# Part of the expert tiles' table made before routing ends, first tiles started inside the graph loop

## The chip, the cores and the metric

One program on one core of a Trainium2 chip. The metric is the device time in microseconds (us) of one execution. Below, PE is TensorE, DVE is VectorE, ACT is ScalarE, POOL is GpSimd and SP is SyncE, whose queue here only starts transfers.

## The reference

A layer on x (16 graphs of 512 nodes, 256 channels): a graph attention block and then a mixture-of-experts block, each behind a layer norm and added to its input. Cut to what matters:

```python
def _L0_gnn_ref(x, W, a, beta, mask):
    h = jnp.einsum('bnc,cf->bnf', x, W)
    s1 = jnp.einsum('bnf,f->bn', h, a1)
    s2 = jnp.einsum('bnf,f->bn', h, a2)
    e = jax.nn.leaky_relu(s1[:, :, None] + s2[:, None, :], negative_slope=0.2)
    att = jax.nn.softmax(e * mask[None, :, :], axis=2)
    return jax.nn.elu(jnp.einsum('bij,bjf->bif', att, h) + beta * h)

def _L0_ffn_ref(x, Wg, bg, W1, b1, W2, b2):
    logits = jnp.einsum('bsd,de->bse', x, Wg) + bg
    topk_vals, topk_idx = jax.lax.top_k(logits, 2)
    topk_w = jax.nn.softmax(topk_vals, axis=-1)
    # 8 experts; hidden size 512, gated
    h = jnp.einsum('bsd,edf->bsef', x, W1) + b1
    a, g = jnp.split(h, 2, axis=-1)
    expert_out = jnp.einsum('bsef,efd->bsed', jax.nn.silu(a) * g, W2) + b2
    return jnp.einsum('bse,bsed->bsd', weights_per_expert, expert_out)

x = x + _L0_gnn_ref(_layernorm(x), ...)
x = x + _L0_ffn_ref(_layernorm(x), ...)
```

The kernel computes only the two experts that each of the 8192 tokens chooses, so 16384 token rows in all.

## The kernel before

**Graph phase.** `graph_steps` runs 20 steps on every engine. In step i an engine does its part for up to five graphs at once, one in each stage: `G[0]` is graph i (project x), `G[1]` is i-1 and `G[2]` is i-2 (scores, softmax, attention), `G[3]` is i-3 (second layer norm, transposes) and `G[4]` is i-4 (gate, top 2, routing). The first six and the last steps are unrolled, the middle runs as a loop. Inside a step the order on each engine is written out by hand, in a function `step`; engines meet through semaphores. The last steps are called late here: there `G[1]` is empty. Step 17 routes graph 13 and normalises graph 14, step 18 routes graph 14, and step 19 does nothing but route graph 15.

**Routing of a graph.** PE makes the logits (`gate`). DVE finds the two largest, makes one-hots, and their sum `m16` (`chosen`). PE multiplies it with a triangle and adds the counts so far, `macc` (`ranks`), which gives each row its place behind the rows of earlier graphs. DVE turns that into row numbers and adds the graph's counts to `macc` (`ranked`, `slots`), and POOL sends the normalised rows of the graph to their places in the DRAM tensor `expert_rows`, one region per expert, with 8 indirect transfers (`scatter`). POOL's step is: `rstd2` of `G[3]`, `scaled_h`, `rstd1` of the next graph, then the 8 scatters of `G[4]`. DVE's `shift2` (the tile `nm`) waits for `rstd2`, and ACT's `normalise_x1` waits for `shift2`.

**Between the phases.** PE multiplies `macc` with ones (the counts of all experts). From them DVE makes a table of 71 tiles, 256 rows each: `tabe` is the expert of a tile and `tabr` its first row. A region's last tile is filled up with pad rows, 8 writes from SP, at places given by the counts. Then SP waits for the pads, all scatters and all stores of x1.

**Expert phase.** Tile t has buffers t mod 2. SP loads its rows by a transposing transfer into `xsT` (and their weights and token numbers into `xm`). On PE, `hidden(t)` is 4 blocks (FA) of 12 matmuls, each 6 for one half of the gated pair; `results(t)` is 24 matmuls. ACT makes `sil` and `ah`, DVE makes `act` and `al` from each block, then the row weights. PE runs `hidden(t+1)`, `results(t)`, and so on, always one tile ahead. ACT and DVE scale `ys`, and POOL adds it to the output by an indirect transfer with accumulation, two per tile (`add`). The adds of a tile start when those of the tile before have landed. SP's `next_rows(t)` loads tile t+2 once `hidden(t)` is through.

## Time and profile before

| what | before |
|---|---|
| median of 3 runs | 943.13 us (940.57, 943.13, 943.2) |
| profiled execution, its time | 940.29 us |
| its span in the profile | 938.5 us |
| PE busy | 843.6 us, 90% of the span |
| DVE, ACT, POOL busy | 665.0, 553.9, 441.5 us |
| PE's granted clock, mean | 0.968 |

The span is what the profile covers, from the first instruction to the last; the execution's time is 1.8 us longer. Busy shares are means over two phases with different limits, so each phase has to be read by itself. Clock 1.00 is 2.4 GHz, clock 0.50 is 1.2 GHz. A row of the timeline gives start, duration, engine, line, instruction, tiles and the count of instructions merged in it; in brackets stands the idle time of the engine before it and what ended that.

### The profile page before, as it was taken

The page shows a single profiled execution, that of the slowest core. Times are in us where ns is not written, and L with a number is a line of the kernel's source. Part 1 is how long each engine was busy: PE and PEld are TensorE (multiplying, and loading weights), DVE is VectorE, ACT ScalarE, POOL GpSimd, SP SyncE. Part 2 cuts the span into 40 slices and gives each one's busy share as a digit, 9 for nine tenths or more (in the row PEclk, how much of TensorE's full clock was granted, in tenths as well). Part 3 has the DMA queues.
Part 4 walks back from the last instruction along what each step waited for, and adds up shares of the span by engine and source line. Part 5 has one row for each costly group of instructions (what it writes and reads, how often), then busy time and mean ns, then how long its engine had stood idle before and what let it go on. Part 6 is the DMA issues. An engine that isn't in the chain of part 4 may idle for free. (4 is left out here: it accounts for less than half of the span.)

```text
span 938.5 us, 28402 instructions
## 1 busy us (share of the span) xinstructions
PE 843.6 (90%) x6798; PEld 746.2 (80%) x6799; DVE 665.0 (71%) x2358; ACT 553.9 (59%) x1179; POOL 441.5 (47%) x373
## 2 busy tenths in 40 slices
PE   4687799899899644999999999999999999999994
PEld 2566688788788533888888888888888888888883
DVE  5899899899898852666666666666666666666663
ACT  4788787787787621555555555555555555555552
POOL 4222577777777762233333333333333333334334
PEclk9899999999999956999999999999999999999998
DMA  8832544344343335454445454445444445454542
GB/s 295 335 113 102 213 164 149 122 165 158 124 147 142 114 121 147 59 68 68 68 68 68 68 68 68 68 68 68 67 68 65 70 63 69 63 74 62 70 62 34
DMA packets 137967, 98.03 MB, mean 104 GB/s; under 512 B 101136, under 2 KB 123984, under 8 KB 137808
## 3 DMA queue, kind: packets, MB, share of 16 engines
q1 hardware_dynamic: 110928, 61.75, 24.8%
q0 software_dynamic: 26592, 35.67, 21.8%
q10 hardware_dynamic: 416, 0.26, 0.1%
q8 instruction: 12, 0.20, 0.1%
q14 instruction: 19, 0.16, 0.1%
HBM read 32.33 MB, written 46.70 MB: 84 GB/s over the span
## 5 line engine op out<-in xcount | busy, mean ns | idle before, releaser
L612 POOL DMA_INDIRECT out_dram<-ys,tok x142 | 221.3, 1559 | 354.0 <-DVE ys L1396 319.0
L806 PE MATMUL bank<-xsT,w1h 128*128 128x256 f16 x2272 | 342.5, 274 | 17.4 <-DMA xsT<-expert_rows 17.4
L1011 ACT ACTIVATE sil<-bank,b1T 128x256 f32<-128x256 f32 x284 | 134.7, 474 | 216.0 <-PE bank L806 182.5
L806 PEld LDWEIGHTS bank<-xsT,w1h 128*128 x2272 | 223.0, 98 | 43.9 <-issue 17.4
L1364 DVE SCALAR_TENSOR_TENSOR act<-bank,b1S,sil 128x256 f32<-128x256 f32 x284 | 137.2, 484 | 147.6 <-ACT sil L1011 134.2
L806 PE MATMUL bank<-xsT,w1l 128*128 128x256 f16 x1136 | 217.6, 273 | 0.0
L597 POOL DMA_INDIRECT expert_rows<-xn,slot x128 | 144.6, 1129 | 50.9 <-issue 45.6
L819 PE MATMUL bank<-w2h,ah 128*128 x568 | 154.8, 273 | 0.0
L819 PE MATMUL bank<-w2l,ah 128*128 x568 | 154.8, 273 | 0.0
L819 PE MATMUL bank<-w2h,al 128*128 x568 | 154.8, 273 | 0.0
L1023 ACT ACTIVATE ah<-act 128x256 f16<-128x256 f32 x284 | 116.8, 411 | 28.2 <-DVE act L1364 27.0
L727 PE MATMUL bank<-hs,pT 128*128 128x257 f32 x512 | 124.0, 385 | 6.6 <-DVE zb L1229 6.3
L1386 DVE SCALAR_TENSOR_TENSOR al<-act,ah 128x256 f16<-128x256 f32 x284 | 118.5, 417 | 11.1 <-ACT ah L1023 8.6
L806 PEld LDWEIGHTS bank<-xsT,w1l 128*128 x1136 | 111.5, 98 | 13.2
L727 PEld LDWEIGHTS bank<-hs,pT 128*128 128x128 f32 x512 | 93.3, 190 | 21.0 <-issue 7.1
L1032 ACT ACTIVATE ys<-bank,wout 128x256 f32<-128x256 f32 x142 | 66.2, 466 | 40.5 <-PE bank L819 40.5
L695 PE MATMUL bank<-wxc,xT 128*128 128x258 f32 x256 | 66.3, 403 | 26.1 <-ACT hs L936 19.0
L695 PEld LDWEIGHTS bank<-wxc,xT 128*128 128x128 f32 x256 | 47.4, 198 | 37.5 <-ACT hs L936 14.7
L1396 DVE SCALAR_TENSOR_TENSOR ys<-b2b,wrow,ys 128x256 f32<-128x256 f32 x142 | 62.6, 481 | 10.2 <-issue 6.8
L819 PEld LDWEIGHTS bank<-w2h,ah 128*128 128x128 f16 x568 | 55.6, 98 | 6.5
L819 PEld LDWEIGHTS bank<-w2l,ah 128*128 128x128 f16 x568 | 55.6, 98 | 6.4
L819 PEld LDWEIGHTS bank<-w2h,al 128*128 128x128 f16 x568 | 55.6, 98 | 6.4
(135 smaller groups left out, 1056.7 us busy)
## 6 DMA issues: line engine op xcount, KB each, us to landing
xt<-in_x_dram SPq DMA_DIRECT2D x16, 512.0 KB, 4.8
xr<-in_x_dram SPq DMA_DIRECT2D x16, 512.0 KB, 3.3
out_dram<-xr SPq DMA_DIRECT2D x16, 512.0 KB
w1h<-in_L_ffn_W_dram SPq DMA_DIRECT2D x7, 512.0 KB, 8.1
w1l<-in_L_ffn_W_dram SPq DMA_DIRECT2D x7, 512.0 KB, 6.2
expert_rows<-pad SPq DMA_DIRECT2D x9, 260.0 KB, 2.3
out_dram<-ys,tok POOLq DMA_INDIRECT x142, 3.9
expert_rows<-xn,slot POOLq DMA_INDIRECT x128
```

Of the source, the lines that this page charges most:

```text
L597: pool.indirect_dma_start(out=rows_d, out_offset=bass.IndirectOffsetOnAxis(ap=slot[s][:, i:i + 1], axis=0), in_=xn2[s][:, i % NI, :], in_o ...
L612: pool.indirect_dma_start(out=acc_d, out_offset=bass.IndirectOffsetOnAxis(ap=tok[s][:, j:j + 1], axis=0), in_=ys[s][:, j, :], in_offset=No ...
L695: i_ = pe.matmul(bank[3 + n % 2][:, 0:C + 2], xT[:, k, n * P:(n + 1) * P], wxc[:, k, :], start=(k == 0), stop=(k == KC - 1))
L727: i_ = pe.matmul(bank[7][:, 0:C + 1], pT[i % 2][:, j, :], hs[s][:, j, 2:C + 3], start=(j == 0), stop=(j == NI - 1))
L806: i_ = pe.matmul(o, w[:, e * KC + k, f:f + P], xsT[s][:, h * KC + k, :], start=(n_ == 0), stop=(n_ == 3 * KC - 1))
L819: i_ = pe.matmul(bank[y_bank(s, j)][:, 0:C], a[s][:, k, j * P:(j + 1) * P], w[:, e * KF + k, :], start=(n_ == 0), stop=(n_ == 3 * KF - 1))
L1011: act_(sil[m % 2][:, :], bank[2 + m][:, 0:T], ACT.Silu, bias=b1T[:, bass.ds(e * MT + m, 1)], scale=1.0 / (SX * SW)).then_inc(sil_done, 1)
L1023: act_(ah[s][:, m, :], act[m % 2][:, :], ACT.Copy, scale=SA / (SX * SW)).then_inc(ah_done, 1)
L1032: act_(ys[s][:, j, :], bank[y_bank(s, j)][:, 0:C], ACT.Identity, scale=wout[s][:, j:j + 1]).then_inc(yb_done, 1)
L1364: ve.scalar_tensor_tensor(act[m % 2][:, :], bank[2 + m][:, T:2 * T], b1S[:, bass.ds(e * MT + FA + m, 1)], sil[m % 2][:, :], ALU.add, ALU.m ...
L1386: ve.scalar_tensor_tensor(al[s][:, m, :], act[m % 2][:, :], SA / (SX * SW), ah[s][:, m, :], ALU.mult, ALU.subtract).then_inc(al_done, 1)
L1396: ve.scalar_tensor_tensor(ys[s][:, j, :], b2b[:, bass.ds(e, 1), :][:, 0, :], wrow[s][:, j:j + 1], ys[s][:, j, :], ALU.mult, ALU.add).then_ ...
```

## The change

Four things.

1. **Two tables instead of one.** In step 17, which routes graph 13, `macc` holds the counts of graphs 0 to 12 (`BA` is 13). PE multiplies these with ones there, and DVE makes from them a table of the first 45 tiles (`NA`): only full tiles of those 13 graphs (`full_tiles`, in four pieces in DVE's step). The bias columns are also made there (`bias_rows` on PE, `bias_columns` on DVE). The other 26 tiles come from a table made after DVE's `result(1, 1)` and `result(2, 0)` (`rest_tiles`).
2. **Tile 0 in the graph loop.** SP loads tiles 0 and 1 as soon as the first table is there. Half of `hidden(0)` runs on PE in step 19, between the gate of graph 15 and its ranks (`HA` is 15); the other half follows the loop. The final counts are multiplied behind `hidden(1)`. The 8 pad writes and the waits for the last scatters stand beside the first tiles and before tile 44's load. The loops over tiles on SP, PE and ACT are split in two, with the wait for the second table between.
3. **The end.** `hidden(70)` is cut in half, with `results(69)` between; ACT and DVE do `result(69)` inside tile 70.
4. **Order inside the graph step.** On ACT `plus_s1`, `probs_t`, `gap_exp`, `exp_z` and the weight conversions change places; on DVE `negate`, the late `slots` (now behind `shift2`) and one weight conversion do. The gates of graphs 14 and 15 use another PSUM bank.

SP's part (the lines that leave are the waits and loads in their old place):

```diff
+    BA = B - 3
+    HA, HB = B - 1, None
+    NA = 2 * BA * N // T - (E - 1)
+    NB = NT - NA
+    HALF = (NA - 3) // 2
...
-            sp.wait_ge(table, 1)
-            for e in range(E):
-                c_e = sp.value_load(cnti[0:1, e:e + 1], min_val=0, max_val=TOK)
-                sp.dma_start(tile_of(rows_d[bass.ds(c_e + e * R, T), :]), pad[:, :, :]).then_inc(zdone, 16)
...
                 return sp.value_load(tabr[0:1, bass.ds(t, 1)], min_val=0, max_val=E * R)
 
-            sp.wait_ge(table, 3)
-            first_rows = [first_row(t) for t in range(2)]
-            sp.wait_ge(zdone, 16 * (E + 2))
-
-            for s in range(2):
-                sp.wait_ge(scattered[s], 16 * 2 * NI * (B // 2))
-                sp.wait_ge(x1_out[s], 16 * (B // 2))
-
...
+            sp.wait_ge(tab_full, 1)
+            first_rows = [first_row(t) for t in range(2)]
+            for s in range(2):
+
+                sp.wait_ge(scattered[s], 16 * 2 * NI * ((BA + 1 - s) // 2))
+            for s in range(2):
+                load_rows(first_rows[s], s)
+                load_meta(first_rows[s], s)
+            next_rows(0, 0)
+            sp.wait_ge(counted, 1)
+            pads(range(0, 3))
+            next_rows(1, 1)
+            pads(range(3, 6))
+            next_rows(2, 0)
```

...and further down, before the second half of its loop:

```diff
+            sp.wait_ge(tab_rest, 1)
+            sp.wait_ge(zdone, 16 * (E + 2))
+            for s in range(2):
+                sp.wait_ge(scattered[s], 16 * 2 * NI * (B // 2))
+                sp.wait_ge(x1_out[s], 16 * (B // 2))
```

PE, the graph step, the first tiles and the end:

```diff
+                if routed(G, HA):
+                    first_hidden(range(FA // 2))
                 if G[0]:
...
+                    bias_rows()
+                if G[4] and late(G):
+                    ranks(G[4], rank_ps[1] if routed(G, BA) else rank_ps[0])
                 if G[0]:
                     project(G[0], 1)
...
+            def hidden(t, s, e, blocks=range(FA)):
+
+                if 0 in blocks:
+                    pe.wait_ge(xs_in[s], 16 * ((t - s) // 2 + 1) if isinstance(t, int) else t * 8 + (16 - 8 * s))
+                for m in blocks:
                     wait(pe, act_done, FA * t - FA + m + 1 if not isinstance(t, int) or t > 0 else 0)
                     for half in range(2):
                         o = bank[2 + m][:, half * T:(half + 1) * T]
...
+            def first_hidden(blocks):
+
+                if 0 in blocks:
+                    pe.wait_ge(wlo_done, 2 * NCH)
+                    pe.wait_ge(tab_full, 1)
+                hidden(0, 0, expert(0), blocks)
+
+            def bias_rows():
+
+                pe.wait_ge(a_done, NI * B)
+                pe.transpose(bank[2][:, 0:E * MT], b1n[:, :], idf[0:E * MT, 0:E * MT]).then_inc(b1t_ps, 1)
+
...
+                if ps is rank_ps[1]:
+
+                    pe.matmul(bank[4][:, 2 * NI * E:2 * NI * E + E], ones16[:, :], macc[:, :], start=True, stop=True)
+                if ps is rank_ps[0]:
...
+            if HA is None:
+                first_hidden(range(FA // 2))
+            if HB is None:
+                first_hidden(range(FA // 2, FA))
             hidden(1, 1, expert(1))
+
+            pe.wait_ge(macc_done, B)
+            pe.matmul(bank[1][:, 0:E], ones16[:, :], macc[:, :], start=True, stop=True).then_inc(cnt_ps, 1)
...
             hidden(2, 0, expert(2))
             results(1, 1, expert(1))
-            with pe.Fori(1, (NT - 3) // 2) as j:
+
...
             t = NT - 3
             hidden(t + 1, 1, expert(t + 1))
             results(t, 0, expert(t))
-            hidden(t + 2, 0, expert(t + 2))
+            hidden(t + 2, 0, expert(t + 2), range(FA // 2))
             results(t + 1, 1, expert(t + 1))
+            hidden(t + 2, 0, expert(t + 2), range(FA // 2, FA))
             results(t + 2, 0, expert(t + 2))
```

ACT's step, its core (the other moves are alike):

```diff
-                if m := tile_at(G, 0, 2):
-                    probs_t(*m)
                 if G[1]:
                     plus_s1(G[1], 1)
...
                     weights_high(u)
+                if m := tile_at(G, 0, 2):
+                    probs_t(*m)
                 if m := tile_at(G, 0, 1):
...
+                    plus_s1(G[1], 2)
                 if G[0]:
                     evict_xT(*G[0])
-                if G[1]:
-                    plus_s1(G[1], 2)
                 if m := tile_at(G, 1, 1):
...
                     probs_t(*m)
-                for u in weight_units(G)[1:2]:
-                    weights_high(u)
                 if G[1]:
                     plus_s1(G[1], 3)
-                for u in weight_units(G)[2:3]:
-                    weights_high(u)
+                if G[4]:
+                    gap_exp(*G[4])
...
-                if m := tile_at(G, 3, 1):
-                    probs(*m)
+                if G[2]:
+                    exp_z(*G[2])
                 for u in weight_units(G)[3:4]:
                     weights_high(u)
                 if G[0]:
+                    evict_h(*G[0], 2)
+                if G[0]:
                     evict_h(*G[0], 3)
-                if G[2]:
-                    exp_z(*G[2])
+                if m := tile_at(G, 3, 1):
+                    probs(*m)
                 if m := tile_at(G, 3, 2):
                     probs_t(*m)
                 if G[0]:
```

DVE's step and the two tables:

```diff
@@ -1116,20 +1185,24 @@
                     attended(*m)
                 if G[4]:
                     chosen(G[4])
+                if routed(G, BA):
+                    bias_columns()
+                if G[4] and late(G):
+                    ranked(G[4], rank_ps[1] if routed(G, BA) else rank_ps[0])
+                if routed(G, BA):
+                    full_tiles(0)
                 if G[1]:
                     scores(G[1], 2)
-                if G[4] and late(G):
-                    ranked(G[4], rank_ps[1])
-                if G[4] and late(G):
-                    slots(G[4])
                 if G[3]:
                     shift2(*G[3])
                 for u in weight_units(G)[1:2]:
...
+                if G[4] and late(G):
+                    slots(G[4])
+                if G[1]:
+                    negate(G[1], 2)
                 if next_graph(G):
                     moments1(*next_graph(G))
-                if G[1]:
-                    negate(G[1], 2)
                 if G[1]:
                     leaky(G[1], 3)
                 if next_graph(G):
...
                     attended(*m)
+                if routed(G, BA):
+                    full_tiles(1)
                 if G[4] and not late(G):
                     slots(G[4])
+                if routed(G, BA):
+                    full_tiles(2)
+                if routed(G, BA):
+                    full_tiles(3)
                 if G[1]:
...
+            def bias_columns():
+
+                ve.wait_ge(b1t_ps, 1)
+                ve.tensor_copy(b1T[:, :], bank[2][:, 0:E * MT]).then_inc(b1t_sb, 1)
+                ve.tensor_scalar(b1S[:, :], bank[2][:, 0:E * MT], SX * SW, None, ALU.mult).then_inc(b1t_sb, 1)
+                ve.wait_ge(b1t_sb, 2)
+
+            def full_tiles(part):
+
+                t = slice(0, NA)
+                if part == 0:
+                    ve.wait_ge(rank_done, BA + 1)
+                    ve.memset(one8[:, :], 1.0)
+                    ve.memset(done_[:, E:E + 1], 0.0)
+                    then(ve.tensor_copy(cntp[:, :], bank[4][:, 2 * NI * E:2 * NI * E + E]))
+                    then(ve.tensor_scalar(nti[:, :], cntp[:, :], T.bit_length() - 1, None, ALU.logical_shift_right))
+                    then(ve.tensor_copy(nfull[:, :], nti[:, :]))
+                if part == 1:
+                    then(ve.tensor_tensor_scan(ends[:, :], one8[:, :], nfull[:, :], 0.0, ALU.mult, ALU.add))
+                    then(ve.tensor_tensor(ge[:, :, :], s_io[:, t].unsqueeze(2).broadcast_to((P, NA, E)), ends[:, :].unsqueeze(1).broadcast_to((P, NA, E)), ALU.is_ge))
+                if part == 2:
+                    ve.tensor_reduce(ex[:, t], ge[:, :, :], AX, ALU.add)
+                    then(ve.tensor_tensor(gn[:, :, :], ge[:, :, :], nfull[:, :].unsqueeze(1).broadcast_to((P, NA, E)), ALU.mult))
+                if part == 3:
+                    then(ve.tensor_reduce(stt[:, t], gn[:, :, :], AX, ALU.add))
+                    ve.tensor_scalar(tabe[:, t], ex[:, t], float(E - 1), None, ALU.min)
+                    then(ve.tensor_tensor(srow[:, t], s_io[:, t], stt[:, t], ALU.subtract))
+                    then(ve.tensor_scalar(srow[:, t], srow[:, t], float(T), None, ALU.mult))
+                    ve.scalar_tensor_tensor(tabr[:, t], ex[:, t], float(R), srow[:, t], ALU.mult, ALU.add).then_inc(tab_full, 1)
+
+            def count():
+
+                ve.wait_ge(cnt_ps, 1)
+                then(ve.tensor_copy(cnt[:, :], bank[1][:, 0:E]))
+                ve.tensor_copy(cnti[:, :], cnt[:, :]).then_inc(counted, 1)
+
```

```diff
@@ -1396,19 +1515,23 @@
                     ve.scalar_tensor_tensor(ys[s][:, j, :], b2b[:, bass.ds(e, 1), :][:, 0, :], wrow[s][:, j:j + 1], ys[s][:, j, :], ALU.mult, ALU.add).then_inc(y_sb, 1)
 
             tile(0, 0)
+            count()
             tile(1, 1)
             result(0, 0)
             tile(2, 0)
             result(1, 1)
+            rest_tiles(0)
             tile(3, 1)
             result(2, 0)
+            rest_tiles(1)
+            rest_tiles(2)
+            ve.wait_ge(tab_rest, 1)
             with ve.Fori(2, (NT - 1) // 2) as j:
                 tile(2 * j, 0)
                 result(2 * j - 1, 1)
                 tile(2 * j + 1, 1)
                 result(2 * j, 0)
-            tile(NT - 1, 0)
-            result(NT - 2, 1)
+            tile(NT - 1, 0, between=True)
             result(NT - 1, 0)
 
```

**The order on PE at the end of the graph steps.** These are PE's rows from the gate of graph 15 on, `bank<-wg,x2T`; `m_118` with `tri` and `ones` are the ranks, `b1n` the bias, the last `macc` the counts. Before:

```order
L752 MATMUL bank<-wg,x2T 128x8 x8
L771 MATMUL bank<-m_118,tri 128x32
L773 MATMUL bank<-m_118,ones_60 128x24
L773 MATMUL bank<-m_118,ones_60 128x16
L773 MATMUL bank<-m_118,ones_60 128x8
L775 MATMUL bank<-macc,ones_60 128x32
L788 MATMUL bank<-idf,b1n 128x64
L791 MATMUL bank<-macc,ones_60 128x8
L825 TENSOR_LOAD tabe
L825 ISA x2
L806 ISA
L806 MATMUL bank<-xsT_140,w1h 128x256
```

In the changed kernel, from the same gate on (`L813` are the transposes before it):

```order
L813 MATMUL bank<-idf,xn2f 128x128 x8
L826 MATMUL bank<-wg,x2T 128x8 x8
L732 TENSOR_LOAD tabe
L732 ISA x2
L726 ISA
L726 MATMUL bank<-xsT_141,w1h 128x256
L726 ISA
L726 MATMUL bank<-xsT_141,w1h 128x256 x3
```

and, after four half blocks of that kind, the ranks, which are `m_135` here:

```order
L726 MATMUL bank<-xsT_141,w1l 128x256
L848 MATMUL bank<-m_135,tri 128x32
L850 MATMUL bank<-m_135,ones_60 128x24
L850 MATMUL bank<-m_135,ones_60 128x16
L850 MATMUL bank<-m_135,ones_60 128x8
L852 MATMUL bank<-macc,ones_60 128x32
L732 TENSOR_LOAD tabe
```

Half of tile 0's first product now stands between the gate and the ranks of graph 15, and the bias and the counts are gone from there.

**The order on DVE in step 17.** From `m16` of graph 13 on: `slot` is its row numbers, `nm` is `shift2` of graph 14, `xr<-zb,xr` is `residual` of graph 15. Before:

```order
L1282 TENSOR_TENSOR m_118<-oh 128x32
L1289 TENSOR_REDUCE msum<-m_118 128x8
L1294 TENSOR_TENSOR rk<-oh,bank 128x64
L1302 TENSOR_REDUCE rkr<-rk 128x8
L1304 TENSOR_TENSOR macc<-macc,msum 128x8
L1305 COPY xn_85<-toki 128x4
L1306 COPY xn_85<-ixf 128x4
L1310 SCALAR_TENSOR_TENSOR slot_123<-ixf,rkr 128x8
L1173 SCALAR_TENSOR_TENSOR nm_109<-mv_103,rs_108 128x4
L1226 RECIPROCAL rinv<-bank 128x1
L1229 SCALAR_TENSOR_TENSOR zb_90<-bank,rinv,zb_90 128x256
L1159 SCALAR_TENSOR_TENSOR xr_82<-zb_90,xr_82 128x1024
```

In the changed kernel, first the piece around `nm`:

```order
L1245 COPY b1T<-bank 128x64
L1246 TENSOR_SCALAR b1S<-bank 128x64
L1439 TENSOR_REDUCE msum<-m_135 128x8
L1444 TENSOR_TENSOR rk<-oh,bank 128x64
L1254 MEMSET one_71 128x8
L1255 MEMSET done__69 128x1
L1256 CAST cntp<-bank 128x8
L1257 TENSOR_SCALAR nti<-cntp 128x8
L1258 CAST nfull<-nti 128x8
L1323 SCALAR_TENSOR_TENSOR nm_126<-mv_120,rs_125 128x4
L1452 TENSOR_REDUCE rkr<-rk 128x8
```

and then the piece before `residual`:

```order
L1260 SCALAR_TENSOR_TENSOR ends<-one_71,nfull 128x8
L1261 TENSOR_TENSOR ge<-s_io,ends 128x360
L1263 TENSOR_REDUCE ex<-ge 128x45
L1264 TENSOR_TENSOR gn<-ge,nfull 128x360
L1266 TENSOR_REDUCE stt<-gn 128x45
L1267 TENSOR_SCALAR tabe<-ex 128x45
L1268 TENSOR_TENSOR srow<-s_io,stt 128x45
L1269 TENSOR_SCALAR srow<-srow 128x45
L1270 SCALAR_TENSOR_TENSOR tabr<-ex,srow 128x45
L1309 SCALAR_TENSOR_TENSOR xr_99<-zb_107,xr_99 128x1024
```

The table's work and the bias columns are new between `m16` and `residual`, and `slot` of graph 13 comes behind `nm` of graph 14.

## Rows read from the trace of the kernel before

**Rows 1.** Busy us of the engines (count), clock, DMA share, in two stretches

```profile
350.00:360.00 10.00, 0.00 (x0) 0.00 (x0) 3.60 (x10) 0.00 (x0) 7.61 (x8) 0.50 0.85 306
420.00:500.00 80.00, 80.00 (x735) 71.71 (x734) 51.30 (x175) 41.87 (x101) 31.08 (x20) 1.00 0.48 68
```

**Rows 2.** Timeline of PE, from graph 15's gate to tile 1

```profile
340.82 3.58 PE L752 MATMUL bank<-wg,x2T 128*128 128x8 f32 x16 [0.69 <-ACT x2T L949]
346.61 0.21 PE L771 MATMUL bank<-m,tri 128*128 128x32 bf16 x1 [2.20 <-DVE m L1282]
...
365.12 1.03 PE L806 MATMUL bank<-xsT,w1h 128*128 128x256 f16 x4 [17.36 <-DMA xsT<-expert_rows]
...
368.93 0.92 PE L806 MATMUL bank<-xsT,w1h 128*128 128x256 f16 x4
...
372.53 0.60 PE L806 MATMUL bank<-xsT,w1h 128*128 128x256 f16 x4
...
380.39 0.60 PE L806 MATMUL bank<-xsT,w1h 128*128 128x256 f16 x4
```

**Rows 3.** Timeline of SP's queue between the phases

```profile
329.01 0.34 SPq L446 DMA_DIRECT2D out_dram<-xr  x1
349.16 9.01 SPq L464 DMA_DIRECT2D expert_rows<-pad  x8
361.71 1.34 SPq L477 DMA_TRANSPOSE xsT<-expert_rows  x1
```

**Rows 4.** The tile xsT: from issue to landing, all 71 loads

```profile
DMA to landing us min/median/max: 3.2/4.2/4.7
```

**Rows 5.** Timeline of DVE, two rows of a middle graph step

```profile
237.32 0.16 DVE L1173 SCALAR_TENSOR_TENSOR nm<-mv,rs 128x4 f32<-128x4 f32 x1 [1.21 <-POOL rs L587]
...
240.94 0.16 DVE L1310 SCALAR_TENSOR_TENSOR slot<-ixf,rkr 128x8 int32<-128x8 f32 x1
```

**Rows 6.** Timeline of POOL, the same step: first scatter, end of rstd2

```profile
241.93 1.88 POOL L597 DMA_INDIRECT expert_rows<-xn,slot  x1 [0.54 <-issue]
...
253.99 1.04 POOL L587 TENSOR_TENSOR rs<-ve,halfs 128x4 f32<-128x4 f32 x1
```

**Rows 7.** Waits from 110 to 300 us: us in total, times, longest

```profile
DVE nm L1173 <- POOL rs L587: 14.3, 11, 2.3
```

**Rows 8.** Timeline of DVE in steps 17 and 18, rows with idle time

```profile
323.23 0.16 DVE L1173 SCALAR_TENSOR_TENSOR nm<-mv,rs 128x4 f32<-128x4 f32 x1 [1.88 <-POOL rs L587]
...
326.62 1.23 DVE L1199 TENSOR_TENSOR xn<-xn2f,xn 128x1024 f16<-128x1024 f32 x1 [1.30 <-ACT xn L942]
...
332.27 0.19 DVE L1244 SCALAR_TENSOR_TENSOR lg<-bank,bgb 128x32 f32<-128x32 f32 x1 [1.85 <-PE bank L752]
```

**Rows 9.** Timeline of DVE, the table and the bias columns

```profile
347.79 0.17 DVE L1331 COPY cnt<-bank 128x8 f32<-128x8 f32 x1
...
349.13 0.75 DVE L1340 TENSOR_TENSOR ge<-s_io,ends 128x568 f32<-128x568 f32 x1
...
353.56 0.23 DVE L1351 COPY b1T<-bank 128x64 f32<-128x64 f32 x1
```

**Rows 10.** Timeline of PE, results of tiles 69 and 70

```profile
920.11 0.27 PE L819 MATMUL bank<-w2h,ah 128*128 x1
...
922.73 0.27 PE L819 MATMUL bank<-w2h,ah 128*128 x1
```

**Rows 11.** Timeline of DVE, last al and first ys of tile 70

```profile
922.06 0.43 DVE L1386 SCALAR_TENSOR_TENSOR al<-act,ah 128x256 f16<-128x256 f32 x1
...
924.99 0.48 DVE L1396 SCALAR_TENSOR_TENSOR ys<-b2b,wrow,ys 128x256 f32<-128x256 f32 x1 [0.23 <-ACT ys L1032]
```

**Rows 12.** Timeline of POOL, the last adds (tile 69's second, tile 70's two)

```profile
927.21 1.55 POOL L612 DMA_INDIRECT out_dram<-ys,tok  x1 [0.30 <-issue]
931.66 1.55 POOL L612 DMA_INDIRECT out_dram<-ys,tok  x1 [2.90 <-issue]
933.52 1.55 POOL L612 DMA_INDIRECT out_dram<-ys,tok  x1 [0.30 <-issue]
```

221 lines of the change are left out of this document (124 added, 97 removed).

## The prediction

> **What bounds the kernel now.** I read first the busy time by stretches. In the expert phase PE is busy 80.00 of 80 us at full clock while DVE is busy 51 and ACT 42 [rows 1]: PE is the bound, and a tile costs 380.39 - 372.53 = 7.86 us of it [rows 2]. Nothing in the change takes a matmul away there. Between the phases there is the opposite, a stretch of 10 us in which PE does nothing and the transfers are busy at 0.85 [rows 1]. The timeline of PE gives its length: the gate of graph 15 starts at 340.82 and lasts 3.58, so it ends at 344.40; the ranks follow at 346.61; the first expert matmul starts at 365.12, after 17.36 us idle, when the load of its rows lands [rows 2]. The timeline of SP says what that load stood behind: the pads from 349.16 for 9.01 us, then the wait for the last scatters, and only at 361.71 the transposing load [rows 3]. Third comes the graph phase. DVE is nearly full there, but its one idle place in each step is before `nm`, 1.21 us, until POOL's `rs` [rows 5]; there are 11 such waits between 110 and 300 us, 14.3 us in total [rows 7]. So POOL closes the loop: `nm` at 237.32, `slot` at 240.94 to 241.10 [rows 5], the first of 8 scatters at 241.93, and `rs` for the next `nm` from 253.99 to 255.03 [rows 6]. That is 17.7 us a step. Last comes the tail: PE is through 2.6 us after 922.73 [rows 10], but the last add starts at 933.52, since tile 70's first add waits for tile 69's second one to land: 931.66 against 927.21 [rows 12].
>
> **The first tile inside step 19.** It needs three things by the end of the gate: the table, its rows, and a free PE.
>
> *The table on DVE.* The old table and bias start at 347.79 and 353.56 [rows 9]. That is 5.8 us for the 15 instructions of the table. The new one drops three copies and small ones (0.17 each, 0.5 in all) and adds two memsets. Its four large instructions have 360 elements instead of 568. At 0.75 us for 568 [rows 9] they cost between 0.48 (in proportion) and 0.75 (if it were all fixed); I take 0.53, which saves 0.9. The two bias copies cost 0.4 (0.23 for the first). Sum: 5.8 - 0.5 - 0.9 + 0.1 = 4.5, less 0.2 for waits that now have other work in them, plus 0.4: about 4.7 us, with 4.2 and 5.6 as ends. What hides it: DVE's idle places in steps 17 and 18, which are 1.88 before `nm`, 1.30 before `xn` and 1.85 before `lg`, together 5.03 us [rows 8]. The first can't be filled wholly. The bias and the first piece of the table (1.4 us) go into it, but 0.6 us of `slots` leave it to stand behind `nm`. Behind `nm` 3.3 + 0.6 = 3.9 us of work is left for the 3.15 of the other two. So the logits of graph 14, and with them the moments, `rs` and `nm` of graph 15, are 0.7 us late. POOL agrees: `slot` of graph 13 moves behind `nm` at 323.23, so its scatters start some 1.3 us later, and they end just when the late moments come. The gate of graph 15 then ends at 345.1.
>
> *The rows.* `tabr` is ready at about 328. SP's next item ahead is the store of x1 for graph 15, at 329.01 before [rows 3]. It waits for DVE's x1, which now is late by the table (3.9 - 1.3 = 2.6 us), so it leaves at about 331.7. Then the load starts at about 332.2, and with 4.2 us, at most 4.7, to landing [rows 4] the rows are in by 337. PE wants them at 345.1. That cover is 8 us.
>
> *PE.* `hidden(0)` took 372.53 - 365.12 = 7.41 us, with 3.81 of them before the clock came up at 368.93 [rows 2]. I take the same 7.41, since the clock is low at the gate too (16 matmuls in 3.58 us). If the work of the gate lets the clock come up at once, 1.9 us less. Between the halves stand graph 15's ranks, 5 small matmuls, 0.4 us. Their input is ready 346.61 - 344.40 = 2.2 us after the gate, and the first half of `hidden(0)` takes between 2.6 and 4.5, so PE does not wait; `slots` of graph 15 is late by up to 2.3, and queued behind it on DVE is `act` of tile 0. That is wanted by `hidden(1)` only. So `hidden(0)` ends at 345.1 + 7.4 + 0.4 = 352.9 instead of 372.53: **19.6 us less**.
>
> **What stood between, now beside the tiles.** Scatters of graph 15 run until about 362 on POOL, whose first add wants it at about 365. The count on PE (one matmul) is behind `hidden(1)`; DVE waits for it before `act` of tile 1, which costs DVE its lead, but `hidden(2)` comes only after `results(0)`, 2.62 us later [rows 10], and DVE then needs about 4.5 us for four blocks against PE's 7.86 a tile. The 26 tile table is about 4.5 us of DVE in three places, and a tile leaves DVE 7.86 x (1 - 51.30/80) = 2.8 us free [rows 1]: two tiles take it up, and PE is a tile ahead. SP is the narrow place. The three pads before tile 3's load need the count, at 358.1 + 1.4, and 9.01/8 = 1.13 us each [rows 3], so they end at 362.9; the load starts then and lands by 362.9 + 4.2 = 367.1, with 4.7 by 367.6. PE wants it at 352.9 + 2 x 7.86 = 368.6, behind `hidden` and `results` of two tiles. That is one microsecond of cover; I count 0, with 0 and 3 as ends (a pad and a load in each other's way). A rule of the Trainium skill, DMA: Bandwidth & Descriptors, section on queues, rings and completion order, speaks against this: a DMA engine takes the descriptors of one queue in their order, so the load's share would stand behind what is left of three pads. By it the sum would be 1 to 2 us less, an estimate; no row here has a load right behind a pad.
>
> **The end.** With `hidden(70)` halved, `results(69)` comes 2.62 us sooner, and `results(70)` has to wait for the last `al`, which before was done at 922.49 [rows 11], 2.4 us after `hidden(70)` ended at 920.11 [rows 10]. So tile 70's `ys`, at 924.99 to 925.47 before [rows 11], ends at 927.9, and its first add can start 0.9 later, at 928.8. Tile 69's second add was at 927.21; its matmuls are 2.6 us earlier, and its `ys` no longer stands behind all of tile 70 on ACT and DVE, which I put at 1.4 more, so it leaves at about 923.2, at worst 924.6. 931.66 - 927.21 = 4.45 us later the next may go: 927.7, at worst 929.0. The later of this and 928.8 decides. The last add starts 1.86 after 928.8, at 930.7, instead of 933.52 [rows 12]: **2.9 us less**. PE's own wait of 2.4 us costs nothing, since POOL ends last.
>
> **The order inside the graph steps.** On ACT `exp_z` (1024 elements in one instruction; one of that size takes DVE 1.23 us [rows 8]) goes ahead of two evictions. It can make PE's spread of s2 late by 0.5 to 1.2 us. It is hidden by DVE's 1.21 before `nm` [rows 5], and between `nm` and `slot` on DVE stands the same work as before. So POOL's loop of 17.7 us stays: 0, with -2 and +2 over the phase as ends (first steps, where weights are converted, included).
>
> **Sum.** 19.6 + 2.9 = 22.5 us, against the profiled execution's own 940.29: 917.8. The median shown is 2.8 above that execution, so its successor may be measured between 917.8 and 920.6. I say 919.
>
> **Rivals.**
> *A load or a pad late in the first tiles.* For it: 0.85 of the transfers busy when pads and scatters met [rows 1], and one microsecond of cover. Against it: scatters are nearly done when the pads start. It would give 2 to 6 us back: 921 to 925. Chance 0.15.
> *The graph steps get shorter.* For it: 14.3 us of waits for POOL [rows 7]. Against it: the loop through POOL has the same work. If each of 11 steps gave 0.4 us, and the clock came up at once (1.9), 912. Chance 0.12.
> *Tile 0 is not ready and the change does not do what it says.* Then PE stands inside step 19 with graph 15's ranks queued behind. It needs the load 8 us late; a load 14 us late would leave only 5 us of gain in this place, 933. Chance 0.04.
> *Slower.* `exp_z` ahead of the evictions makes DVE late before `nm` in every step. The first 1.21 us are free; to eat 22.5 us over 15 steps it must be 1.21 + 1.5 = 2.7 us late in each. The largest item moved is 1.2. At 3.5 us late: 15 x 2.3 - 22.5 = 12 slower, 952. Chance 0.03.
>
> **The numbers.** Forecast 0.66, rivals 0.15, 0.12, 0.04, 0.03. The range from 913 to 924 takes in most of the first two rivals, and the ends of the unknown prices (1.9 for the clock, 3 for the pads, 2 for the steps). 0.3% of this kernel is 2.8 us, about what a measurement can tell from no change: faster 0.96, same 0.01, slower 0.03.
>
> **What would show it.** PE's idle time before the first matmul of `xsT` is under 1 us instead of 17.36, and that matmul starts at about 345; the first matmul of tile 1 comes at 352.9; PE has no wait for `xsT` in tiles 2 and 3; `nm` in the middle steps is still 17.7 us apart; PE waits once, 2.4 us, for `al` near the end, and the last add starts 2.8 after tile 70's `ys`. I am wrong if a wait for a transfer of several us stands in the first tiles, if the steps' period changes by 0.3 us or more, or if the first half of `hidden(0)` stands waiting and holds up the ranks.

## The result, and the profile after

The changed kernel takes 924.88 us (median of 4, 924.24 to 925.61) beside 942.12 of the kernel before on the same chip: ratio 0.982 [0.981, 0.984]. That is 17 us faster, where 22.5 was forecast by spans; in time the forecast was 919 (913 to 924), and 924.88 lies 0.9 us past the range's upper end. Its profiled execution took 924.24 with a span of 922.3, 16.2 less than before. A second set of the same kernel, `after_again`, has 925.86, ratio 0.983 [0.981, 0.986].

The stretches, as in [rows 1] (busy us of PE, PEld, DVE, ACT, POOL with counts, clock, DMA share, GB/s):

```profile
350.00:360.00 10.00, 10.00 (x86) 8.40 (x85) 5.73 (x27) 5.66 (x13) 6.79 (x7) 0.88 0.40 121
380.00:400.00 20.00, 18.71 (x172) 16.51 (x170) 14.71 (x54) 9.26 (x24) 7.07 (x5) 1.00 0.51 77
420.00:500.00 80.00, 80.00 (x735) 71.70 (x734) 52.23 (x179) 42.35 (x103) 31.08 (x20) 1.00 0.53 70
```

The hole at 350 to 360 is filled; from 420 on PE is as full as before. A new hole is at 380 to 400: 18.71 of 20.

PE's timeline, for [rows 2]:

```profile
345.11 3.58 PE L826 MATMUL bank<-wg,x2T 128*128 128x8 f32 x16 [0.69 <-ACT x2T L1010]
...
348.54 1.01 PE L726 MATMUL bank<-xsT,w1h 128*128 128x256 f16 x4
...
352.33 0.69 PE L726 MATMUL bank<-xsT,w1h 128*128 128x256 f16 x4
...
353.07 0.18 PE L848 MATMUL bank<-m,tri 128*128 128x32 bf16 x1
...
355.82 0.62 PE L726 MATMUL bank<-xsT,w1h 128*128 128x256 f16 x4
...
388.75 0.64 PE L726 MATMUL bank<-xsT,w1h 128*128 128x256 f16 x4 [1.28 <-DVE act L1483]
```

`hidden(0)` starts with no idle time behind the gate, the clock comes up 3.8 us later, the ranks follow at 353.07, and tile 1 starts at 355.82. Before, tile 1 started at 372.53: 16.7 us are gained of the 19.6 forecast here. At 388.75, the first block of `hidden(5)`, PE waits for `act` of tile 4.

SP's queue, for [rows 3], and the landing of xsT, for [rows 4]:

```profile
332.84 0.34 SPq L469 DMA_DIRECT2D out_dram<-xr  x1
335.22 1.35 SPq L488 DMA_TRANSPOSE xsT<-expert_rows  x1
...
362.65 2.98 SPq L504 DMA_DIRECT2D expert_rows<-pad  x3
366.56 1.91 SPq L488 DMA_TRANSPOSE xsT<-expert_rows  x1
```

```profile
DMA to landing us min/median/max: 3.2/4.1/5.0
```

No transfer made PE wait. The load of tile 0 landed 5.0 us after 335.22, 8 us before PE wanted it. The load of tile 3, behind three pads, landed 3.9 us after 366.56, and PE wanted it at 371.59: one microsecond of cover, as forecast, with both 3 us later. 3.9 is no more than the median of 4.1. So the rule quoted from the Trainium skill, DMA: Bandwidth & Descriptors, section on queues, rings and completion order, costs nothing here; but it had little to act on, since the last packets of the three pads ended at 366.98 and the load's first ones started after 367.5.

DVE and POOL in steps 17 and 18, for [rows 8], with the operation of 1024 elements beside each long scatter:

```profile
325.15 0.16 DVE L1323 SCALAR_TENSOR_TENSOR nm<-mv,rs 128x4 f32<-128x4 f32 x1 [1.94 <-POOL rs L624]
...
326.44 0.53 DVE L1261 TENSOR_TENSOR ge<-s_io,ends 128x360 f32<-128x360 f32 x1
...
329.32 1.22 DVE L1309 SCALAR_TENSOR_TENSOR xr<-zb,xr 128x1024 f32<-128x1024 f32 x1
...
331.60 1.22 DVE L1329 SCALAR_TENSOR_TENSOR xr<-ez,xr 128x1024 f32<-128x1024 f32 x1
...
334.19 0.19 DVE L1394 SCALAR_TENSOR_TENSOR lg<-bank,bgb 128x32 f32<-128x32 f32 x1
...
340.13 0.16 DVE L1323 SCALAR_TENSOR_TENSOR nm<-mv,rs 128x4 f32<-128x4 f32 x1 [2.79 <-POOL rs L624]
```

```profile
326.55 1.36 POOL L634 DMA_INDIRECT expert_rows<-xn,slot  x1 [1.49 <-DVE slot L1460]
...
329.48 1.89 POOL L634 DMA_INDIRECT expert_rows<-xn,slot  x1 [0.30 <-issue]
331.68 1.97 POOL L634 DMA_INDIRECT expert_rows<-xn,slot  x1 [0.30 <-issue]
...
339.06 1.04 POOL L624 TENSOR_TENSOR rs<-ve,halfs 128x4 f32<-128x4 f32 x1
```

The table's `ge` is 0.53 us for its 360 elements, as forecast from [rows 9], and the logits no longer wait. But `nm` of graph 15, at 335.85 before, comes at 340.13, and now waits 2.79 us for POOL. Two scatters took 1.9 us instead of 0.96; each began inside an operation of 1024 elements and ended 0.83 us after that did. The first took 1.36, and began inside `ge`.

The middle steps' waits, for [rows 5 to 7], add up to about the same as before (110 to 300 us):

```profile
DVE nm L1323 <- POOL rs L624: 14.4, 10, 3.5
```

The tail, for [rows 10 to 12], PE, POOL and DVE:

```profile
910.10 0.28 PE L872 MATMUL bank<-w2h,ah 128*128 x1 [2.38 <-DVE al L1505]
```

```profile
904.13 1.56 POOL L649 DMA_INDIRECT out_dram<-ys,tok  x1 [0.30 <-issue]
908.97 1.55 POOL L649 DMA_INDIRECT out_dram<-ys,tok  x1 [3.28 <-DMA out_dram<-ys,tok]
910.82 1.56 POOL L649 DMA_INDIRECT out_dram<-ys,tok  x1 [0.30 <-issue]
915.16 1.55 POOL L649 DMA_INDIRECT out_dram<-ys,tok  x1 [2.78 <-DMA out_dram<-ys,tok]
917.02 1.55 POOL L649 DMA_INDIRECT out_dram<-ys,tok  x1 [0.31 <-issue]
```

```profile
904.59 0.48 DVE L1515 SCALAR_TENSOR_TENSOR ys<-b2b,wrow,ys 128x256 f32<-128x256 f32 x1 [0.26 <-ACT ys L1095]
...
912.38 0.48 DVE L1515 SCALAR_TENSOR_TENSOR ys<-b2b,wrow,ys 128x256 f32<-128x256 f32 x1 [1.12 <-ACT ys L1095]
```

The first `ys` of tile 69 ends at 905.07, but its first add starts at 908.97, when the adds of tile 68 have landed. From the start of `hidden(70)` to the last add it is 917.02 - 899.69 = 17.3 us, before 933.52 - 914.87 = 18.6. The ten profiles that end like this one have 17.2 to 17.9, mean 17.6, and the four that end like the kernel before 18.5 to 18.7.

### The profile page after: what moved, and what is told of

It reads as the page before. It is cut to its first block, busy times and chain, and to the rows that moved or that the text cites. A ratio compares the mean times of both kernels' runs of the same rounds, so it can differ in the third digit from the quotient of the medians.

```text
span 922.3 us, 28423 instructions
## 1 busy us (share of the span) xinstructions
PE 845.0 (92%) x6799; PEld 746.1 (81%) x6800; DVE 667.0 (72%) x2376; ACT 551.6 (60%) x1179; POOL 443.2 (48%) x373
## 4 chain that ended last, share of the span: by engine, by line
PE 62%; POOL 14%; issue 9%; DVE 7%; ACT 3%; DMA 2%; SPq 2%; DVEq 1%; POOLq 0%; ACTq 0%
PE bank L726 38%; PE bank L872 18%; POOL expert_rows L634 11%; PE bank L801 2%; PE bank L769 2%; DVE st L1127 1%; POOL rs L624 1%; DMA w2h<-in_L_ffn_W_dram 1%; PE bank L826 1%; DMA out_dram<-ys,tok 1%; ACT xn2f L1019 1%; POOL rs L565 1%; DVE at_s L1355 1%; DVE em L1367 1%; SPq L434 1%
## 5 line engine op out<-in xcount | busy, mean ns | idle before, releaser
L634 POOL DMA_INDIRECT expert_rows<-xn,slot x128 | 147.2, 1150 | 55.3 <-issue 46.9
L769 PE MATMUL bank<-wxc,xT 128*128 128x258 f32 x256 | 69.1, 416 | 29.4 <-ACT hs L997 20.5
L769 PEld LDWEIGHTS bank<-wxc,xT 128*128 128x128 f32 x256 | 49.5, 206 | 41.8 <-ACT hs L997 13.1
```

The source lines that it names most:

```text
L634: pool.indirect_dma_start(out=rows_d, out_offset=bass.IndirectOffsetOnAxis(ap=slot[s][:, i:i + 1], axis=0), in_=xn2[s][:, i % NI, :], in_o ...
L769: i_ = pe.matmul(bank[3 + n % 2][:, 0:C + 2], xT[:, k, n * P:(n + 1) * P], wxc[:, k, :], start=(k == 0), stop=(k == KC - 1))
```

## The experiments

In the graph phase, executions of the same code differ by some microseconds from step 2 on, and keep that distance. So stages are compared by their own lengths: from `nm` of graph 14 to `nm` of graph 15 (14.98 in the changed kernel, and again in `uncut`, `add68`, `act_old`, `after_again`; 12.62 before), and so on. The times of whole runs tell less: those of every single edit of the changed kernel, 923.6 to 926.2 us, have ratios whose intervals overlap the changed kernel's.

### The order inside the graph steps

`nm` of graph 4 is 1.9 us later after than before (150.10 against 148.17), with the same 1.21 us wait and the same period behind it. `act_old` takes ScalarE's order of before; `dve_old` that of VectorE:

```diff
+                if G[1]:
+                    negate(G[1], 1)
                 if G[4]:
                     choices(G[4])
                 for u in weight_units(G)[0:1]:
                     weights_low(u)
-                if G[1]:
-                    negate(G[1], 1)
```

(and `negate` 2 and the last `weights_low`, beside `residual`, likewise). What the next two texts call graph 3 at 150.1 and 148.2 is graph 4.

> The changed kernel, with the order of ScalarE's operations inside a graph step put back to that of before; VectorE's order, the table in two parts and everything after stay as changed. In the changed kernel nm of graph 3 to 13 comes 1.9 us later than before (150.1 against 148.2, 308.9 against 307.0), all of it lost by 132 us. Theory A: exp_z ahead of two evictions is what costs it in the steps that also convert weights. Then nm is back at 148.2 and 307.0, and the time falls by 1.9, to 923.0. Theory B: VectorE's order costs it: nm stays at 150.1, time 924.9. Theory C: neither order does, the 1 MB loads near 95 us and what they delay are a matter of chance: nm moves by some other amount, up or down, and not by 1.9.

> The changed kernel, with the places of weights_low, negate and residual on VectorE put back to those of before; ScalarE's order, the late slots and the tables stay as changed. Theory A (ScalarE's order costs the 1.9 us of the first steps): nm of graph 3 stays at 150.1, time 924.9. Theory B (VectorE's order costs it): nm of graph 3 at 148.2, time 923.0. Theory C (chance in the first steps' loads): nm by another amount off.

Measured: `act_old` 925.51, ratio 0.984 [0.982, 0.985]; `dve_old` 923.63, 0.981 [0.980, 0.983]. `nm` of graph 4 at 150.75 and 149.79. Neither was back at 148.2, and `uncut`, below, with the changed order untouched, had 148.62. So one profile of each decides nothing here, and more were made.

> The kernel before, with the changed kernel's order inside a graph step on ScalarE and VectorE (weights, negate, residual, exp_z, evictions), and nothing else of the change. Theory A (the order costs about 2 us in the steps that convert weights): nm of graph 4 later than before by 2, near 150.2 where nine executions of kernels with the changed first steps have 148.6 to 152.1, mean 150.6; time 2 more. Theory B (chance in those steps, and the one profiled execution of before was an early one): within 1 us of a second profile of before; time within 0.1% of before.

> The kernel before once more, for a second profile of it. Theory A (the order of the changed kernel costs 2 us in the first steps): nm of graph 4 at 148.2 plus or minus 0.5. Theory B (chance): anywhere between 148 and 152. Time: that of before.

`before_orders`: 942.46 (12 runs), ratio to before 1.002 [1.001, 1.003]. `before_again`: 941.10 (12 runs), 1.000 [0.999, 1.001]. Their profiles, `before_again` first (timeline of DVE, `nm` of graph 4):

```profile
150.66 0.16 DVE L1173 SCALAR_TENSOR_TENSOR nm<-mv,rs 128x4 f32<-128x4 f32 x1 [1.21 <-POOL rs L587]
```

```profile
148.72 0.16 DVE L1173 SCALAR_TENSOR_TENSOR nm<-mv,rs 128x4 f32<-128x4 f32 x1 [1.21 <-POOL rs L587]
```

The kernel before, once more, is 2.5 us later there than in its first profile. The profile on which the forecast rests was an early one. `before_orders`, with the new order, came earlier than `before_again`, against both theories, and its time lies between theirs.

> The changed kernel once more. Theory A (what differs in the first steps is chance from one execution to the next): nm of graph 4 anywhere in 148.6 to 152.1, and not again at 150.1 to the tenth; from nm of graph 14 to nm of graph 15 14.98 again, since that part has shown the same in five kernels. Theory B (the 1.9 us are fixed by the program): nm of graph 4 at 150.1. Time 0.982 of before.

> The changed kernel with both orders inside the graph steps put back, ScalarE's and VectorE's (weights, negate, residual); tables, late slots and tail as changed. Theory A (the orders together cost what the kernel before lost by them, 0.2%, 1.4 to 2.1 us): time 1.4 to 2.1 less than that of after_again. Theory B (they cost nothing; the 0.2% was the luck of the draw over 12 runs): the same within 1 us.

`after_again`: `nm` of graph 4 at 151.36, not at 150.10. `orders_old`: 148.08, and 923.55 us, 0.981 [0.979, 0.983], 2.3 less than `after_again`, the intervals overlapping. Counted from `nm` of graph 0 to that of graph 4, twelve profiles with the new orders have 79.9 to 82.6, mean 81.7, and four with the old ones 79.1, 79.1, 80.9 and 81.8, mean 80.2. The two timed pairs say 1.4 and 2.3 us, the profiles 1.4. So an estimate of what the orders cost is 1.4 to 2.3 us (only the interval of `before_orders`, 0.1 to 0.3%, leaves out no change), and chance moves one execution by as much again. This is not shown beyond doubt: `joined2`, below, has the old orders and gained nothing by them. Which of the two engines' orders it is stays open, as does what the first scatter waits for: it starts anywhere from 99.4 to 103.0 us.

### VectorE and POOL in steps 17 and 18

`table_later`, on VectorE (and the three pieces taken out of step 17):

```diff
+                if routed(G, BA + 1):
+                    full_tiles(1)
+                    full_tiles(2)
+                    full_tiles(3)
                 if G[3]:
                     shift2(*G[3])
```

> The changed kernel, with the three larger pieces of the first table (3.1 us of VectorE) moved from step 17 into step 18, ahead of nm of graph 15, where VectorE waited 2.79 us. Theory A: the table makes nm of graph 15 late only through POOL: it pushes three operations of 1024 elements onto the third and fourth scatter of graph 13, which took 1.89 and 1.97 instead of 0.96. Then the 8 scatters, which still start at 326.5, take 10.4 instead of 12.15, and nm comes 1.8 earlier, at 338.3; time 923.1. Theory B: VectorE's lateness itself is the price: nm 3.1 earlier, 337.0, time 921.8. Theory C: the scatters are long for another reason and stay at 12.1: nm at 340.1, time 924.9. In all three the rows of tile 0 land by 342.5, ahead of the gate's end at 347.

Measured 926.19, 0.984 [0.983, 0.986]; from `nm` to `nm` 15.20, no better. None of the three theories held.

```profile
328.63 2.05 POOL L634 DMA_INDIRECT expert_rows<-xn,slot  x1 [1.49 <-DVE slot L1458]
330.99 1.70 POOL L634 DMA_INDIRECT expert_rows<-xn,slot  x1 [0.30 <-issue]
...
340.63 1.42 POOL L624 TENSOR_TENSOR rs<-ve,halfs 128x4 f32<-128x4 f32 x1
```

```profile
328.52 1.23 DVE L1307 SCALAR_TENSOR_TENSOR xr<-zb,xr 128x1024 f32<-128x1024 f32 x1
...
330.63 1.23 DVE L1347 TENSOR_TENSOR xn<-xn2f,xn 128x1024 f16<-128x1024 f32 x1 [0.88 <-ACT xn L1003]
...
342.31 0.21 DVE L1268 SCALAR_TENSOR_TENSOR tabr<-ex,srow 128x45 int32<-128x45 f32 x1
342.43 0.16 DVE L1321 SCALAR_TENSOR_TENSOR nm<-mv,rs 128x4 f32<-128x4 f32 x1
```

Counted from `nm` of graph 14 (327.23 here) the operations of 1024 elements come 2.9 us earlier, and two of them meet the first two scatters instead of the third and fourth: 2.05 and 1.70 us, 11.6 for the eight instead of 12.15. `rs` took 1.42 instead of 1.04. And the table now stood itself between `rs`, done at 342.05, and `nm`.

`slots_first`:

```diff
+                if G[4] and late(G):
+                    slots(G[4])
                 if G[3]:
                     shift2(*G[3])
                 for u in weight_units(G)[1:2]:
                     weights_low(u)
-                if G[4] and late(G):
-                    slots(G[4])
```

> The changed kernel with one move undone: slots of the late steps stand ahead of nm again, the table stays where it is. Counted from nm of graph 14, which moves by a microsecond or two from one execution to the next with all that follows: scatters of graph 13 started 1.40 us after it and took 12.15, nm of graph 15 came 14.98 after it. Theory A (POOL's scatters bound nm of graph 15, and a scatter that begins while VectorE runs an operation of 1024 elements is held until that ends): the scatters start 0.16 after nm, the fifth one alone begins inside such an operation, and nm of graph 15 comes 12.7 to 13.7 after nm of graph 14. Theory B (only the start moves): 13.7. Theory C (VectorE's own work bounds it): 15.0 or more. Time 1.2 to 2.4 less than the changed kernel's by A.

Measured 924.12, 0.982 [0.981, 0.984]; 13.48 from `nm` to `nm`, 1.5 less.

```profile
326.44 1.07 POOL L634 DMA_INDIRECT expert_rows<-xn,slot  x1 [0.20 <-issue]
...
330.34 1.89 POOL L634 DMA_INDIRECT expert_rows<-xn,slot  x1 [0.30 <-issue]
332.54 1.96 POOL L634 DMA_INDIRECT expert_rows<-xn,slot  x1 [0.30 <-issue]
```

The scatters start 0.17 after `nm` (326.27), as expected. Two and not one were held, at 1.89 and 1.96. C is out; this length does not separate A from B. The ends of the held scatters do (last section). So `slots` behind `nm` costs 1.5 of the 2.36 us: 1.23 by the later start, and 0.3 since the first scatter no longer begins inside `ge` (1.07 instead of 1.36).

`rs_first`, on POOL (and these two taken out of step 17):

```diff
                 if G[3]:
                     rstd2(*G[3])
+                if routed(G, BA + 1):
+                    scatter(BA // 2, BA % 2, 6)
+                    scatter(BA // 2, BA % 2, 7)
```

> The changed kernel; on POOL the last two scatters of graph 13 stand behind rstd2 of graph 15 instead of ahead of it. Theory A (POOL bounds nm of graph 15): its mv was ready 2.8 us before rs started, the sixth scatter ends 2.6 us before the eighth, so nm comes 12.4 after nm of graph 14 instead of 14.98, and the time falls by 2.5. Theory B (VectorE's own lateness through the table bounds it, and POOL only shows it): 14.5 to 15.0, time as the changed kernel's.

`nm` comes 12.48 after `nm`, as A said. Yet the time is 925.47, 0.983 [0.982, 0.985]. Of the 2.5 us gained, 2.0 were given back two operations later (`nm` to `hidden(0)` takes 10.43 instead of 8.41), in ACT's and PE's timeline:

```profile
343.12 1.06 ACT L1006 ACTIVATE xn<-xn2f 128x1024 f16<-128x1024 f32 x1 [2.64 <-DMA expert_rows<-xn,slot]
```

```profile
345.20 3.58 PE L829 MATMUL bank<-wg,x2T 128*128 128x8 f32 x16 [2.71 <-ACT x2T L1013]
```

ACT's `rows_high` of graph 15 writes the buffer that the last scatters of graph 13 read, so it now waits 2.64 us for them to land, and the evictions of x2T, which the gate needs, stand behind it.

### VectorE in the first tiles

PE waited 0.73 to 1.74 us at `hidden(5)` in all eleven profiles that keep the second table's places. `rest_later` spreads the three pieces over tiles 2, 3 and 4; `rest_far`:

```diff
-            rest_tiles(0)
...
-            rest_tiles(1)
-            rest_tiles(2)
+            for t in range(4, 10):
+                tile(t, t % 2)
+                result(t - 1, 1 - t % 2)
+                if t % 2:
+                    rest_tiles((t - 5) // 2)
```

> The changed kernel; on VectorE the three pieces of the second table stand ahead of tiles 3's, 4's and 5's turns one by one (the last piece behind result of tile 3) instead of two of them in one place, and the loop starts at tile 6. Theory A (3.9 us of table work in one place, with VectorE only about a tile's slack ahead, makes act of tile 4 late): PE's wait of 1.3 to 1.7 us at the second block of tile 4 is gone or under 0.3, and hidden(4) to hidden(5) takes 7.9 us instead of 9.3 to 9.8; time 1.4 less than the changed kernel's. Theory B (the wait is VectorE entering its loop, 1.40 us in which it waited for nothing): the wait moves to tile 6 and stays as long.

> The changed kernel; on VectorE the three pieces of the second table stand behind the turns of tiles 5, 7 and 9, and the loop starts at tile 10. Theory A (VectorE is some 4 us late from tile 0 on, catches up by under 3 us a tile, and the table comes on top before it has): with the pieces after it has caught up, no wait of PE over 0.3 us in tiles 0 to 12; time 1.4 less than the changed kernel's. Theory B (each piece, with the 0.9 to 1.4 us in which VectorE stands idle behind it, is too much anywhere): PE waits 0.5 us or more at one of hidden(7), (9), (11).

`rest_later`: 923.71, 0.982 [0.980, 0.984]; the wait moved to `hidden(6)` (and not to a second block of a tile: it is always the first block, which needs the bank that `act` of the tile before empties):

```profile
394.50 0.66 PE L726 MATMUL bank<-xsT,w1h 128*128 128x256 f16 x4 [0.80 <-DVE act L1483]
```

`rest_far`: 923.64, 0.981 [0.979, 0.983], and no wait: `hidden(2)` to `hidden(7)` takes 39.3 us, five times 7.86, where the changed kernel has 40.8. Theory A holds: the table's pieces and the entry of the loop are all still there, and cost nothing once VectorE has caught up. In the changed kernel VectorE is late from tile 0 on:

```profile
355.05 0.88 DVE L1483 SCALAR_TENSOR_TENSOR act<-bank,b1S,sil 128x256 f32<-128x256 f32 x2 [0.89 <-issue]
...
361.32 0.17 DVE L1275 COPY cnt<-bank 128x8 f32<-128x8 f32 x1 [1.44 <-PE bank L884]
```

`act` of tile 0 starts 6.5 us behind `hidden(0)`, since the routing of graph 15 stands ahead of it, and the wait for the counts costs 1.44 more. A table piece is also followed by 0.9 to 1.4 us in which VectorE does nothing.

### The tail

`uncut`:

```diff
-            hidden(t + 2, 0, expert(t + 2), range(FA // 2))
+            hidden(t + 2, 0, expert(t + 2))
             results(t + 1, 1, expert(t + 1))
-            hidden(t + 2, 0, expert(t + 2), range(FA // 2, FA))
             results(t + 2, 0, expert(t + 2))
```

> The changed kernel with the end of before: hidden of tile 70 in one piece, then results of tile 69, then results of tile 70. Theory A: the end is a chain of adds that starts with those of tile 68 (904.1 us) and that the cut doesn't reach, so that the cut is worth 1.0 us: hidden(70) to the end 23.6 us instead of 22.6, time 925.9. Theory B: the cut is worth the 2.9 us forecast, and something else in the new end is late: 25.5 us, time 927.8.

`uncut`: 925.71, 0.985 [0.983, 0.987]. From the start of `hidden(70)` to the last add 18.6 us, as before, against 17.3: the cut is worth 1.3 by this pair, about 1.0 by the mean of the ten. To the end of the span it is 23.8 us, theory A's 23.6 and not B's 25.5.

`add68` (the loop of adds ends one pair of tiles earlier, and tile 68's part is left out of the output):

```diff
+            add(NT - 3, 0, (NT - 3) // 2, side_d)
+            add(NT - 2, 1, (NT - 3) // 2)
             add(NT - 1, 0, NT // 2)
```

> The changed kernel; the two adds of tile 68 go to an array beside the output (this leaves its contributions out of the output), so that tile 69's adds need not wait for them. Theory A (the end is the chain of adds that starts with tile 68's, each tile's waiting for the one before to land): tile 69's first add starts 1.0 after its ys instead of 3.9 after it, at 905.5 by the changed kernel's times, and tile 70's first add starts 1.0 after its own ys, 913.4 instead of 915.16; the end comes 1.8 earlier, 2.8 less than before in all, as forecast. Theory B (landing is no bound, tile 70's ys or POOL is): no change in the end.

`add68`: 924.07, 0.982 [0.980, 0.983].

```profile
907.25 1.69 POOL L650 DMA_INDIRECT out_dram<-ys,tok  x1 [0.30 <-DMA side<-ys,tok]
909.25 1.56 POOL L650 DMA_INDIRECT out_dram<-ys,tok  x1 [0.30 <-issue]
915.00 1.75 POOL L650 DMA_INDIRECT out_dram<-ys,tok  x1 [4.18 <-DVE ys L1518]
917.05 1.55 POOL L650 DMA_INDIRECT out_dram<-ys,tok  x1 [0.30 <-issue]
```

Tile 70's first add starts 0.8 after its `ys` (to 914.20), and the 17.3 us have become 16.0: 1.3 less, where theory A said 1.8. `tail2` keeps the output whole and cuts `hidden(69)` too (ACT and DVE do `result(68)` inside tile 69):

```diff
-            hidden(t + 1, 1, expert(t + 1))
+            hidden(t + 1, 1, expert(t + 1), range(FA // 2))
             results(t, 0, expert(t))
+            hidden(t + 1, 1, expert(t + 1), range(FA // 2, FA))
```

> The changed kernel with hidden of tile 69 cut as well, results of tile 68 between its halves. Theory A (chain of adds): tile 68's adds start 2.6 us sooner against the end of the matmuls, tile 69's may go 1.8 to 2.6 sooner, and tile 70's are then bound by their ys: last add 15.3 us after hidden(70) would have begun, end 1.8 earlier than the changed kernel's. Theory B (landing is no bound): no change, or slower where PE waits for al twice.

From `hidden(70)` to the last add it is 16.0 as well, where A said 15.3 (last add at 918.00, 5.62 behind the start of `results(70)` instead of 6.92). The time is 925.18, 0.982 [0.981, 0.984]; in the profile its `nm` of graph 14 was 1.7 us later than the changed kernel's.

### Joined

`joined` and `joined2` put the edits together. Beside those above, with one scatter behind `rstd2` and not two, there is this one on ScalarE:

```diff
-                if G[3]:
+                if G[3] and not routed(G, BA + 1):
                     rows_high(*G[3])
...
                 if G[3]:
                     evict_x2T(*G[3])
+                if routed(G, BA + 1):
+                    rows_high(*G[3])
```

> The changed kernel with what the runs point to. Step 17: slots ahead of nm, and scan and ge of the first table too. POOL: the last scatter of graph 13 behind rstd2 of graph 15. ScalarE in step 18: the two evictions of x2T ahead of rows_high, which waits for those scatters to land. The second table in three places. hidden of tile 69 cut like that of tile 70. By the causes found: nm of graph 15 comes 12.3 after nm of graph 14 instead of 14.98, and the gate follows as before, 2.6 gained; PE's wait at tile 4 gone, 1.4; the end 1.3. Together 5.3 less than the changed kernel's 924.9: 919.6. Rival: ScalarE's wait for the last scatter or rows_high behind the evictions eats the first gain as in the run with two scatters moved, 922.2. Rival: the wait at tile 4 is the loop's, 921.0.

> The kernel joined (slots, scan and ge ahead of nm in step 17, last scatter of graph 13 behind rstd2, evictions of x2T ahead of rows_high in step 18, both last hidden cut) with the second table behind tiles 5, 7 and 9, and with both orders inside the graph steps put back. If the wait at hidden(5) is VectorE's lag and the orders cost 1.4 us: 5.3 + 1.4 under the changed kernel, 918.2. If the orders cost nothing: 919.6. If the wait only moves: 1.0 more.

`joined`: 920.61, 0.979 [0.977, 0.980]. 12.44 from `nm` to `nm`, 8.41 from there to `hidden(0)` as in the changed kernel, the tail 1.3 shorter. Only 0.45 came at the first tiles, since it has `rest_later`'s places. `joined2`: 920.59, 0.977 [0.975, 0.980]: no wait in the first tiles. `joined` came out 1.0 above its forecast of 919.6, since the wait had moved and not gone. `joined2` should then be 2.4 less than `joined`, 1.0 by that wait and 1.4 by the orders, and the two medians are equal. So these two prices do not add up here, and why stays open. Both beat the changed kernel by 4 to 5 us and the one before by 20. In `joined2`'s profile 1.0 was lost in the tail (last section), and `nm` of graph 0 already came 1.6 us later than in any other (71.11 against at most 69.53).

## Why the prediction was wrong

The main mechanism was as forecast: PE's 17.36 us are gone, `hidden(0)` runs inside step 19, its rows have 8 us of cover, no load is late, and PE waits 2.4 us for `al` at the end, which costs nothing by itself in the changed kernel. The rival of a late load did not come, nor did graph steps get shorter. But the sum was too high in four terms, and in three of them a step of the reasoning failed, two on POOL and one on VectorE:

- **"POOL's loop of 17.7 us stays: 0"** for the order inside the steps. The middle period stayed, but by graph 4 1.9 us were lost. Timed pairs put 1.4 to 2.3 on the orders, about the end of -2 that the text kept; how much of the 1.9 is theirs and how much is chance stays open.
- **"0.7 us late"** for `nm` of graph 15. It was 2.36 late, on top of the 1.9. The step that failed: "they end just when the late moments come". The scatters did start 1.2 later (326.55 against 323.39, less 1.9), but two of them were held by VectorE's long operations and the first by `ge`, so the eight took 12.15 us and not 10.35. The price could be read before. Of the step in [rows 6] the first scatter takes 1.88 us, where five of the other seven take 0.96 or 0.97. It begins inside this operation, which ends at 242.85:

```profile
241.63 1.22 DVE L1159 SCALAR_TENSOR_TENSOR xr<-zb,xr 128x1024 f32<-128x1024 f32 x1
```

- **"two tiles take it up, and PE is a tile ahead"**, for VectorE beside the first tiles. PE waited 1.3 us, and tile 1 to tile 70 took 1.5 longer. The step that failed is the lead: VectorE had none to lose there, and `rest_far`, where it has caught up first, has none of the wait.
- **"2.9 us less"** at the end. It was 1.0 in the span, 1.3 to the last add (about 1.0 by the mean of ten profiles). The step that failed: the text took tile 69's adds to leave with their `ys`, at worst 924.6, and overlooked that they too wait for the landing of the tile before. Tile 68's second add was this one:

```profile
919.31 1.55 POOL L612 DMA_INDIRECT out_dram<-ys,tok  x1 [0.30 <-issue]
```

By the text's own 4.45 and 1.86, tile 69's adds may then start at 923.8 and 925.6, tile 70's at 930.1 and 931.9: 1.6 less than 933.52, not 2.9. `add68` and `tail2` take that wait away and give 1.3 more, 2.6 together.

`hidden(0)` with the ranks took 7.28 instead of 7.8, 0.5 better. So 22.5 - 1.9 - 1.7 - 1.5 - 1.9 + 0.5 = 16.0, against 16.2 measured by spans. The starting point was not at fault: the kernel before took 940.29 in its profiled execution, and 940.7 to 942.1 as median of five sets. That the four misses and chance add up to within 0.2 is no proof of the first one's size. One sum in the rivals does not come out either: with 8 us of cover, a load 14 us late holds PE for 6, which would leave 13.6 of the 19.6 and not 5.

## What to carry to other kernels

When work is moved off a stall, the sum should price each engine at the place where the work lands: does that engine have a lead there, or is it itself the late one? A wait for a landing that repeats every round is followed back round by round to the first that is not bound by it. A row that is twice as long as its neighbours, like the first scatter of a step, is a price: find what it meets before moving work beside it. And one profile of each kernel can't price 2 us in a phase where the same code differs by 2.5.
